# Masks, residual and the first ten query units of an attention kernel in another order

## The diff under test

The masks of q move from VectorE to ScalarE for sets 1 to 3; VectorE keeps set 0 and makes it later. The high and low parts of q get a buffer for each set. GpSimd waits for the first `shift` before its residual work. The first ten query units go between the projections of the last two sets, with units 6 and 7 in banks C and D. The maxima of a set are turned at the end of the scores ahead of it, in a bank of the key ring. In a step of the loop the query side's opening matmuls come ahead of the key side's.

```diff
@@ project
-            if p == 0:
-                dve.wait_ge(wt.marks_ready, 5)
-            dve.wait_ge(low_ready[0], p + 1)
+        def heads():
+            dve.wait_ge(wt.marks_ready, 5)
+            dve.wait_ge(low_ready[0], 1)
             for par in range(2):
-                nc.vector.tensor_scalar(q[p][par][:], q16[p % 2][:], w["head_mark"][:, par:par + 1], None,
-                                        ALU.mult).then_inc(heads_ready, 1)
+                nc.vector.tensor_scalar(q[0][par][:], q16[0][:], w["head_mark"][:, par:par + 1], None,
+                                        ALU.mult).then_inc(first_heads, 1)
...
+        def heads(p):                                      # scalar
+            if p == 1:
+                act.wait_ge(wt.marks_ready, 5)
+            act.wait_ge(low_ready[0], p + 1)
+            for par in range(2):
+                nc.scalar.activation(q[p][par][:], q16[p][:], ACT.Copy,
+                                     scale=w["head_mark"][:, par:par + 1]).then_inc(later_heads, 1)
@@ attend
+    def query_bank(n):
+        return s2_b[n % 2] if n in (6, 7) else s1_b[n % 2]
+
+    def top_bank(m):
+        return s2_b[m * UNITS % RING] if m else s2_b[2]
...
-            elif u == 1:
-                pe.wait_ge(shift_ready, m)
-            else:
-                pe.wait_ge(top_ready, n - 1)
+            elif n in (6, 7):
+                pe.wait_ge(proj.low_ready[1], SETS)
+            else:
+                pe.wait_ge(top_ready, n - 3 if n in (8, 9) else n - 1)
...
         def bar_queries(first):
-            if first % UNITS == 0 and 0 < first <= ALL:
-                turn_top(first // UNITS - 1)
...
         def scores(first, ahead):
-            for n in (first, first + 1):
+            asked = bar_queries(ahead)
+            for n in (first + 1, first):
                 await_key(n)
                 bar(s2_b[n % RING], n)
-            asked = bar_queries(ahead)
+            if first == 0:
+                pe.wait_ge(shift_ready, 1)
             shifts(first)
             all_scores(asked, (first, first + 1))
+            if (first + 2) % UNITS == 0 and first + 2 < ALL:
+                turn_top((first + 2) // UNITS)
@@ write_engines, gpsimd
+            pool.wait_ge(attn.shift_ready, 1)
             for slot in range(SETS):
                 p.residual(slot)
@@ tensor
+            p.queries(SETS - 2)
+            p.keys(SETS - 2)
+            p.values(SETS - 2)
+            p.turn_h(SETS - 1)
+            t.queries(0)
+            p.mask(SETS - 2)
             p.queries(SETS - 1)
             p.keys(SETS - 1)
-            t.queries(0, 2)
+            t.queries(2)
             p.values(SETS - 1)
-            t.queries(2, 4)
+            t.queries(4)
+            t.queries(6)
             p.mask(SETS - 1)
-            t.queries(4, AHEAD)
+            t.queries(8)
+            t.turn_top(0)
@@ scalar
-                p.slot(slot, meanwhile=(lambda: a.slot(2 * SETS + 1, None)) if slot == 0 else None)
+                p.slot(slot, meanwhile={0: lambda: a.slot(2 * SETS + 1, None), SETS - 1: lambda: p.heads(1)}.get(slot))
+            p.heads(2)
             for n in range(ALL_UNITS):
+                if n == 6:
+                    p.heads(3)
                 t.unit(n)
@@ vector
+            p.heads()
             for slot in range(STREAMS, SETS - 1):
                 p.lows(slot)
+            t.query_maxima(0, 2)
             p.lows(SETS - 1)
-            t.query_maxima(0, AHEAD)
+            t.query_maxima(2, 8)
+            t.make_shift(0)
+            t.query_maxima(8, AHEAD)
             t.clear()
...
             for n in range(ALL_UNITS + 3):
-                if n % 2 == 0 and n + AHEAD <= ALL_UNITS:
+                if (n + 2) % attn.UNITS == 0 and n + 2 < ALL_UNITS:
+                    t.make_shift((n + 2) // attn.UNITS)
+                if n % 2 == 0 and n + AHEAD < ALL_UNITS:
                     t.query_maxima(n + AHEAD, n + AHEAD + 2)
                 t.unit(n)
```

More of the change, by code:

```diff
@@ L946, in additive_attention, with project @@
     return parts
-def project(nc, mk, w, norm, links, hT, hT_ready, wt, att, q, k, v, h, barred, banks):
+def project(nc, mk, w, norm, links, hT, hT_ready, wt, att, q, q16, k, v, h, barred, banks):
     sem = mk.sem
-    q16 = mk.sb2("q16", [P, 2, NB], F16)
     zk_b, q_b, v_b, mask_b = (banks["C"], banks["D"]), (banks["E"], banks["F"]), banks["G"], banks["H"]
@@ L963, in project @@
     hi_ready, low_ready = [sem("q_hi_ready"), sem("k_hi_ready")], [sem("q_low_ready"), sem("k_low_ready")]
-    heads_ready = sem("heads_ready")
+    first_heads, later_heads = sem("first_heads"), sem("later_heads")
     v_ready, barred_ready, ones_set = sem("v_ready"), sem("barred_ready"), sem("ones_set")
     def parts_of(p):
-        return q16[p % 2], k[p]
+        return q16[p], k[p]
     def gpsimd(pool):
@@ L1042, in slot @@
             for i in range(2):
-                if i == 0:
-                    after(act, heads_ready, 2 * (p - 1))
                 act.wait_ge(qk_mm[i], p + 1)
@@ L1055, in slot @@
             bar(p)
+        def heads(p):
[5 more added lines that the diff above has]
+                                     scale=w["head_mark"][:, par:par + 1]).then_inc(later_heads, 1)
         parts = Parts()
-        parts.take_h, parts.slot = take_h, slot
+        parts.take_h, parts.slot, parts.heads = take_h, slot, heads
         return parts
@@ L1068, in lows @@
                                                op0=ALU.add, op1=ALU.subtract).then_inc(low_ready[i], 1)
-            if p == 0:
-                dve.wait_ge(wt.marks_ready, 5)
-            dve.wait_ge(low_ready[0], p + 1)
+        def heads():
+            dve.wait_ge(wt.marks_ready, 5)
+            dve.wait_ge(low_ready[0], 1)
             for par in range(2):
-                nc.vector.tensor_scalar(q[p][par][:], q16[p % 2][:], w["head_mark"][:, par:par + 1], None,
-                                        ALU.mult).then_inc(heads_ready, 1)
+                nc.vector.tensor_scalar(q[0][par][:], q16[0][:], w["head_mark"][:, par:par + 1], None,
+                                        ALU.mult).then_inc(first_heads, 1)
         parts = Parts()
-        parts.lows = lows
+        parts.lows, parts.heads = lows, heads
         return parts
@@ L1082, in project @@
     parts.low_ready, parts.v_ready, parts.barred_ready, parts.h_ready = low_ready, v_ready, barred_ready, h_ready
-    parts.ones_set, parts.heads_ready = ones_set, heads_ready
+    parts.ones_set, parts.first_heads, parts.later_heads = ones_set, first_heads, later_heads
     return parts
@@ L1147, in all_scores @@
         def all_scores(asked, keyed):
-            sides = [(s1_b[n % 2], n, True) for n in asked] + [(s2_b[n % RING], n, False) for n in keyed]
+            sides = [(query_bank(n), n, True) for n in asked] + [(s2_b[n % RING], n, False) for n in keyed]
             for j in range(4):
@@ L1159, in await_query @@
             if u == 0:
-                pe.wait_ge(proj.heads_ready, 2 * (m + 1))
+                pe.wait_ge(proj.later_heads if m else proj.first_heads, 2 * m if m else 2)
                 pe.wait_ge(proj.low_ready[1], m + 1)
@@ L1175, in bar_queries, with queries @@
                     await_query(n)
-                    bar(s1_b[n % 2], n)
+                    bar(query_bank(n), n)
                 return (first, first + 1)
             return ()
-        def queries(first, end):
-            for n in range(first, end, 2):
-                all_scores(bar_queries(n), ())
+        def queries(first):
+            all_scores(bar_queries(first), ())
         def turn_top(m):
             pe.wait_ge(spread_ready, m + 1)
-            nc.tensor.transpose(s1_b[1][:, 0:P], spread[:].rearrange("p a c j -> p (a c j)"),
+            if m == 0:
+                pe.wait_ge(proj.low_ready[0], SETS)
+            else:
+                pe.wait_ge(probs_ready, m * UNITS - RING + 1)
+            nc.tensor.transpose(top_bank(m)[:, 0:P], spread[:].rearrange("p a c j -> p (a c j)"),
                                 w["ident"][:]).then_inc(top_mm, 1)
@@ L1190, in await_key @@
             m, u = n // UNITS, n % UNITS
-            if u == 0:
-                pe.wait_ge(shift_ready, m + 1)
             if n == 0:
                 pe.wait_ge(wt.select_ready, 1)
-                for i in range(2):
-                    pe.wait_ge(proj.low_ready[i], SETS)
+            if n < 2:
+                pe.wait_ge(top_ready, UNITS - 1 + n)
+            elif u == 0 or n == 2:
+                pe.wait_ge(shift_ready, m + 1)
             after(pe, probs_ready, n - RING + 1)
         def scores(first, ahead):
-            for n in (first, first + 1):
+            asked = bar_queries(ahead)
+            for n in (first + 1, first):
                 await_key(n)
                 bar(s2_b[n % RING], n)
-            asked = bar_queries(ahead)
+            if first == 0:
+                pe.wait_ge(shift_ready, 1)
             shifts(first)
```

(16 more changed lines are left out.)

## The computation

```python
h = relu(layernorm(x))                        # x: 128 graphs, 128 nodes, 128 features
allowed = (adj > 0) | (adj.swapaxes(1, 2) > 0) | eye
q, k, v = split(h @ Wqkv.T + bqkv)            # 8 heads of 16
scores = einsum('bhqd,bhkd->bhqk', q * scale, k)
attn = softmax(where(allowed, scores, -inf))
ctx = einsum('bhqk,bhkd->bhqd', attn, v)
y = layernorm(h + ctx @ Wo.T + bo)
y = layernorm(y + relu(y @ W1.T + b1) @ W2.T + b2)
x = x + y
```

## The kernel as it stood

| what | before |
|---|---|
| median of 3 runs | 279.97 us (279.0 to 281.07) |
| the profiled execution: its own time, its span | 280.55 us, 278.8 us |
| spans of the eight cores | 274.8 to 278.8 us |
| busy: TensorE, VectorE, ScalarE, GpSimd | 81%, 76%, 47%, 31% |
| chain that ended last: VectorE, TensorE, issue, ScalarE | 40%, 32%, 12%, 7% |
| the slowest core's mean granted TensorE clock | 0.918 |

### One profiled run, no edit

How to read it: one execution, slowest core, us unless ns; L and a number is a source line. 1 busy time by engine, 2 the same in 40 slices (tenths; PEclk the granted TensorE clock), 3 DMA queues, 4 the chain that set the end, 5 groups by cost and what they waited for, 6 DMA issues and landing times.

```text
span 278.8 us, 5890 instructions; the slowest of 8 cores (274.8 to 278.8 us)
## 1 busy us (share of the span) xinstructions
PE 226.4 (81%) x2292; PEld 143.1 (51%) x2292; DVE 210.7 (76%) x600; ACT 131.6 (47%) x285; POOL 85.5 (31%) x87
## 2 busy tenths in 40 slices
PE   4789988899987777887985787989899959995790
PEld 1445444544444555676653443556566734871670
DVE  1799999989998668889999644556664453899993
ACT  3067565557656468898773400333344322341330
POOL 3203344223968111122129800000000041762731
PEclk9599999999999799999998975699999975997996
DMA  6950000000000000000000000000000000000011
GB/s 128 311 155 4 0 0 2 1 0 2 1 0 0 2 0 1 4 1 0 2 1 0 0 2 0 2 5 2 2 5 2 2 2 2 0 0 38 6 63 48
DMA packets 2332, 5.56 MB, mean 20 GB/s; under 512 B 256, under 2 KB 512, under 8 KB 2176
## 3 DMA queue, kind: packets, MB, share of 16 engines
q1 hardware_dynamic: 2304, 5.19, 6.5%
HBM read 4.14 MB, written 1.05 MB: 19 GB/s over the span
## 4 chain that ended last, share of the span: by engine, by line
DVE 40%; PE 32%; issue 12%; ACT 7%; POOL 4%; DMA 3%; DVEq 1%; POOLq 0%; SPq 0%
DVE ffn_xo L1573 3%; DVE norm_z L155 3%; DVE attn_top L1261 3%; DVE gru_split L483 3%; DMA wt_gru_pack<-in_gru_pack 3%; PE bankA L1136 3%; DVE gru_rn L526 2%; DVE gru_state L556 2%; ACT att_probs L755 2%; DVE gru_kept L551 2%; PE bankB L1126 2%; DVE h L155 2%; PE bankH L1230 2%; PE bankG L1219 2%; DVE gru_split L481 2%
## 5 line engine op out<-in xcount | busy, mean ns | idle before, releaser
L144 POOL TENSOR_TENSOR norm_rstd<-norm_vareps,minus_half 128x4 f32<-128x4 f32 x16 | 16.7, 1046 | 54.7 <-DVE norm_vareps L130 54.7
L144 POOL TENSOR_TENSOR ffn_norm_rstd<-ffn_norm_vareps,minus_half 128x4 f32<-128x4 f32 x4 | 4.3, 1078 | 72.5 <-DVE ffn_norm_vareps L130 72.5
L1261 DVE TENSOR_REDUCE attn_top<-bankA 128x4 f32<-128x512 f32 x16 | 11.0, 690 | 20.2 <-PE bankB L1136 18.1
L120 DVE BATCH_NORM_STATS2 norm_stats<-x_sb 128x6 f32<-128x128 f32 x64 | 13.9, 279 | 4.9 <-DMA x_sb<-in_x 4.6
L1241 ACT ACTIVATE attn_probs<-bankC 128x512 f32<-128x512 f32 x11 | 6.5, 595 | 22.0 <-PE bankD L1136 22.0
L573 POOL TENSOR_TENSOR gru_zh<-gru_z,gru_state 128x512 f32<-128x512 f32 x8 | 10.2, 1270 | 21.1 <-ACT gru_z L454 21.1
L1136 PE MATMUL bankB<-k,q 32*128 32x128 f16 x192 | 15.2, 231 | 0.0
L1136 PE MATMUL bankA<-k,q 32*128 32x128 f16 x192 | 15.2, 231 | 0.0
L155 DVE TENSOR_SCALAR norm_z<-x_sb,norm_mv,norm_rstd 128x128 f32<-128x128 f32 x48 | 14.4, 363 | 0.4 <-POOL norm_rstd L144 0.3
L1136 PEld LDWEIGHTS bankA<-k,q 32*128 32x128 f16 x192 | 12.4, 97 | 2.0 <-issue 2.0
L1573 DVE SCALAR_TENSOR_TENSOR ffn_xo<-ffn_centred,ffn_rstd,ffn_lifted 128x128 f32<-128x128 f32 x16 | 11.5, 775 | 1.2 <-DVE ffn_centred L1560 1.2
(11 more groups left out here) (345 smaller groups left out, 746.3 us busy)
## 6 DMA issues: line engine op xcount, KB each, us to landing
pack<-in_pack SPq DMA_DIRECT2D x1, 1030.5 KB, 11.2
x_sb<-in_x SPq DMA_DIRECT2D x4, 256.0 KB, 10.0
adj<-in_adj SPq DMA_DIRECT2D x4, 256.0 KB, 10.6
out<-ffn_xo SPq DMA_DIRECT2D x3, 256.0 KB, 2.3
wt_gru_pack<-in_gru_pack SPq DMA_DIRECT2D x1, 579.0 KB, 7.4
row_pack<-in_row_pack SPq DMA_DIRECT2D x1, 384.0 KB, 12.8
out<-ffn_xo SPq DMA_DIRECT2D x2, 128.0 KB, 1.9
```

The costliest lines, as they stand in the source:

```text
L120: nc.vector.bn_stats(norm.stats[i % 2][:, g, :], x[:, graph(g)])
L144: nc.gpsimd.tensor_tensor(norm.rstd[s][:], norm.vareps[s][:], w["minus_half"][:], ALU.pow).then_inc(norm.rstd_ready, 1)
L1261: nc.vector.reduce_max(top[m][:, pair, 4 * half:4 * half + 4], by_graph(s1_b[u % 2][:]), AX.X).then_inc(top_ready, 1)
```

## Timing with the edit

The edit saved 3.6% of the run time.

The changed kernel takes 269.87 us (median of 4 runs, 268.93 to 271.47) against 280.05 us before on the same chip. The ratio is 0.9643, with a 95% interval of 0.9582 to 0.9703: some 10 us faster. The profiled execution after has its own time of 269.41 us and a span of 267.6 us.

What follows compares the result with a forecast made beforehand. The prediction took a back-and-forth chain between VectorE and TensorE, from the projections to the first key scores, as the bound. It summed 8.7 + 1.5 + 1.5 - 0.7 = 11 us, forecasting 269 us, range 264.5 to 274.5.

Steps and rivals of the forecast that it cites:

- First term: Last normalisation of h: without GpSimd's work and two sets' masks VectorE is done some 3.4 us earlier, counted as 2 us.
- Second term: First maxima to the first loop step's last opening matmul: TensorE's work and maxima overlap, 8.7 us with the First term.
- Third term: Clock of 0.50 at 170 to 175 us, behind the stops: denser work keeps some at 1.00, 1.5 us.
- Fourth term: Set boundaries: turning the maxima earlier may return 0.5 us at each of three, 1.5 us in all.
- Fifth term: ScalarE's six masks, mostly in its idle time: 0.7 us taken off for exponentials that wait behind them.
- The slower outcome that was named as possible: New order leaves TensorE at 0.50 clock from 150 to 165 us: about 283 us; chance of slower 0.04.

## Looking back

### Why the time came out as forecast, and where the sum behind it did not

The kernel took 269.87 us where 269.0 us were forecast, inside the range of 264.5 to 274.5. The sum behind that was wrong in most of its terms, and that the errors cancelled is luck: ahead of the loop's first scores the change gave 11.9 us where 10.2 us were forecast (8.7 and 1.5 of clock), and the loop, forecast 0.8 us shorter (1.5 less 0.7), became 1.1 us longer.

- **The main cause is the relief of VectorE ahead of the loop.** GpSimd's residual no longer runs beside VectorE's normalisation and masks, and the masks of three sets left VectorE. These two moves alone took the kernel from 280.23 to 272.63 us, a ratio of 0.9712, about 8 of the 10 us. Delaying GpSimd alone, by one wait, gave 274.51 against 279.71 us.
- **First term (TensorE gets the last h 2 us earlier): mechanism right, size too small.** The normalisation fell from 2.54 to 1.10 us as said, and TensorE's 3.09 us stop went. VectorE was done 3.3 us earlier, close to the 3.4 us forecast, and TensorE got the last h 3.2 us earlier (3.3 us with the two moves alone): the projections ahead of it in its queue took almost nothing of the gain. And with the two moves alone the first maxima came 6.5 us earlier. The forecast left out two steps behind that h: from the turn of that h to the end of TensorE's projections for the last set passed 5.6 us behind the stop, largely at the lower clock, and 4.0 us with the two moves; and the mask of the last set, 1.63 us beside GpSimd, stood right ahead of the first maxima (1.6 us of the chain). The mask of the set before it, 1.93 us, was as slow but cost nothing there, as VectorE stood 2.54 us behind it.
- **Second term (query units overlap with the projection; with the first term 8.7 us, so 6.7 us for itself): right, and somewhat high.** With the first ten query units put back behind the projection and on two banks, the changed kernel took 275.87 us, ratio 0.9838 against 0.9643: 5.5 us, clock included, most of it (4.7 us) ahead of the loop. First and second term together were forecast at 8.7 us, with 1.5 us of clock beside them; the path from the normalisation of the first set's h to the end of the loop's first opening matmuls (those that open a PSUM bank for the scores) became 11.9 us shorter.
- **Third term (clock, 1.5 us): a cost by itself, and mis-sized.** Behind TensorE's stop of 3.09 us the granted clock was 0.66 over 5 us (between the 2.4 and 1.2 GHz levels), and 0.50 at 170 to 175 us. Matmuls whose results nobody reads, put into those stops of the kernel before with nothing else changed, held it at 1.00 and gave 4 us (276.27 against 280.23), of which 0.8 us came from a mask that fell beside another operation of GpSimd. The rest, some 3 us, is not added to the other terms: it lies inside both. The Trainium skill, "TensorE: Matmul & The Clock Gate", section "HAM oscillation — how this bites in real kernels", says that waits between bursts of matmuls set the clock back, burst after burst, and advises to restructure the loop. The trace agrees: 0.66 behind the stop, 1.00 with the stop filled.
- **Fourth term (1.5 us from turning the maxima earlier in the loop): this step failed.** The loop became 1.1 us longer, 51.9 against 50.8 us, although its mean granted clock was higher, 0.98 against 0.96. The forecast took the new place of the turn from the diff and passed over the new order of the opening matmuls, which stands in the same function: TensorE now waits for two maxima with the key side's openings, which need neither, queued behind them. With that order alone put back the kernel took 264.05 us (ratio 0.9409, 0.9381 to 0.9437) and the loop 47.1 us. The order therefore costs 4.7 us in the loop and 1.1 us ahead of it. Against the 49.6 us that the old loop took at full clock the earlier turn is then worth about 2.5 us, more than the 1.5 forecast; one set of the loop took 12.1 us with it and 13.0 us without, 0.9 us a set where 0.5 were forecast. The turn was not run by itself.
- **Fifth term (0.7 us for exponentials behind ScalarE's masks): not seen.** A pair of masks took 2.17 us on ScalarE, but the loop with masks on ScalarE, GpSimd delayed and all else as before took 49.9 us, with GpSimd alone delayed 50.3 us.
- **The slower outcome that was named as possible (283 us, if TensorE stayed at half clock from 150 to 165 us) did not come:** the clock was 1.00 there up to 160 us and 0.66 over the next 5 us.

Scaled by the ratios to one kernel before of 280 us, the parts nearly close: relief 8.1 us, new order of the query units 5.5 us, earlier turn about 2.5 us (from the loop's length), together 16.1 us, less 6.6 us for the order of the openings, which leaves 9.5 us against 10.0 measured. The relief was measured in the old order and the new order on top of the relief, so these shares hold for the parts taken in that sequence.

The slowdown beside GpSimd is a matter of which operations meet. The Trainium skill, "SBUF — State Buffer", section "Who interferes with whom", says that VectorE and GpSimd share a pair of SBUF ports as an exclusive lock, that `tensor_scalar` can take it, and that `tensor_reduce` on trn2 never contends. The traces agree on both sides: four `tensor_scalar` together went from 1.10 to 2.54 us beside GpSimd, and in the changed kernel, with GpSimd busy 4.83 of 5 us at 165 to 170 us, the maxima took 0.69 us each as elsewhere. VectorE's work there is mostly such maxima, and the residual was cheap where the change put it. The traces add that GpSimd's operation matters too. Of the four instructions of the slow normalisation, 0.34 us each without GpSimd, the longest took 1.36 us and ended 0.1 us behind GpSimd's `tensor_tensor` of 1.26 us; the others took 0.43 to 0.65 us. The last set's mask took 1.60 to 1.80 us beside a `tensor_tensor` on seven of the eight cores of the kernel before (on the eighth GpSimd was done by then), and 0.87 us on all eight where the filled stops moved it beside GpSimd's `tensor_scalar`, which itself took 1.76 instead of 1.49 us. So VectorE was not held up for a whole instruction of GpSimd by every pair of operations that met; the dear one was `tensor_scalar` beside `tensor_tensor`.

### What to carry to other kernels

Ask of every stretch on the chain which engine works beside it on an errand that nobody waits for: one wait on GpSimd gave half of this change's gain. When a step of an in-order engine has several openings to issue, those that wait for nothing go first; price such a swap per step times the number of steps. Read the whole diff of a function for its order of issue, and split a total into stretches between fixed marks, since a right total can hide a loss of 6 us.

### What the runs showed of the hardware beyond that

Matmuls that only fill TensorE's waits are not free once the wait is short. Fourteen of 512 columns in TensorE's stop of 3.09 us brought the first maxima 2.4 us forward, 0.8 us of it by the mask that fell beside another operation of GpSimd. Six of them took 1.46 us. With masks and residual moved, they pushed the next pair of maxima back by 0.9 and 0.7 us where TensorE would have waited 0.21 us for the pair, and by 0.1 us where it would have waited 1.0 us (0.78 and 0.21 us). That kernel took 273.3 us with them and 272.6 us without, a difference within the noise.

The clock did not fall after every short stop. The changed kernel stood 1.37 us at 158.7 us, after it had been busy throughout from 154 to 158 us, and was granted 0.66 over the next 5 us; with the key side's openings first it stood 0.94 us at the same place and kept 1.00.
